# The value projection ahead of the key projection in the opening of a fused attention and feed-forward kernel

**Trace summary.** How to read it: one execution, slowest core, us unless ns; L and a number is a source line. 1 busy time by engine, 2 the same in 40 slices (tenths; PEclk the granted TensorE clock), 3 DMA queues, 4 the chain that set the end, 5 groups by cost and what they waited for, 6 DMA issues and landing times.

```text
span 1662.7 us, 26753 instructions; the slowest of 8 cores (1658.5 to 1662.7 us)
## 1 busy us (share of the span) xinstructions
PE 1628.9 (98%) x8368; PEld 764.0 (46%) x8368; DVE 1094.4 (66%) x1757; ACT 808.6 (49%) x1443; POOL 171.1 (10%) x91
## 2 busy tenths in 40 slices
PE   4999999999999999999999999999999999999999
PEld 2455555555555444444444444444444444444444
DVE  5545565665567776676866767677586766867664
ACT  6556666666666634434344343444435344343440
POOL 0000000000000111020111211111020110201101
PEclk9999999999999999999999999999999999999999
DMA  7545765765332333322332333223323233233322
GB/s 240 180 101 128 138 142 124 138 145 123 94 102 87 83 103 92 92 91 80 115 90 81 104 81 114 79 81 96 98 89 87 96 93 103 85 88 102 92 71 72
DMA packets 92905, 174.71 MB, mean 105 GB/s; under 512 B 5472, under 2 KB 66912, under 8 KB 91744
## 3 DMA queue, kind: packets, MB, share of 16 engines
q1 hardware_dynamic: 82368, 162.52, 33.0%
q0 software_dynamic: 10400, 10.49, 5.5%
HBM read 131.05 MB, written 52.43 MB: 110 GB/s over the span
## 4 chain that ended last, share of the span: by engine, by line
PE 94%; DMA 2%; DVE 2%; ACT 1%; issue 1%; SPq 0%; DVEq 0%; ACTq 0%
PE B L269 13%; PE B L357 13%; PE B L198 13%; PE B L343 13%; PE B L329 13%; PE B L183 12%; PE B L295 12%; PE B L210 2%; PE B L169 2%; DMA x_tm<-x 1%; DMA ae<-rec 1%; PE B L303 1%; PE B L316 0%; DVE B L614 0%; DVE qm L578 0%
## 5 line engine op out<-in xcount | busy, mean ns | idle before, releaser
L847 POOL TENSOR_TENSOR xb<-xb,bo_bc 128x1024 f32<-128x1024 f32 x64 | 159.4, 2491 | 1096.8 <-DMA xb<-x 936.9
L183 PE MATMUL B<-WT_wk,XF 128*128 128x512 bf16 x1024 | 242.9, 382 | 1.8 <-DVE WT_wk L379 1.8
L198 PE MATMUL B<-WT_wv,XF 128*128 128x512 bf16 x1024 | 240.9, 379 | 1.7 <-DVE kf_tm L430 1.7
L343 PE MATMUL B<-WT_wvf,k_act 128*128 128x512 bf16 x1024 | 239.3, 379 | 0.0
L329 PE MATMUL B<-WT_wr,xr 128*128 128x512 bf16 x1024 | 239.3, 379 | 0.0
L816 ACT ACTIVATE th<-B 128x512 f32<-128x512 f32 x128 | 76.1, 595 | 324.0 <-PE B L329 206.4
L295 PE MATMUL B<-xk,WT_wkf 128*128 128x512 bf16 x1024 | 227.4, 379 | 0.0
L269 PE MATMUL B<-XF,WT_wq 128*128 128x512 bf16 x1024 | 224.1, 379 | 0.0
L788 ACT ACTIVATE ae<-ae 128x512 f32<-128x512 f32 x128 | 80.1, 630 | 190.0 <-DVE ae L595 190.0
L430 DVE SCALAR_TENSOR_TENSOR kf_tm<-B,ae 128x512 bf16<-128x512 f32 x128 | 88.4, 691 | 113.1 <-ACT ae L683 112.1
L198 PEld LDWEIGHTS B<-WT_wv,XF 128*128 128x128 bf16 x1024 | 99.7, 98 | 122.0 <-issue 3.6
(11 more groups left out here) (73 smaller groups left out, 1765.9 us busy)
## 6 DMA issues: line engine op xcount, KB each, us to landing
x_tm<-x SPq DMA_DIRECT2D x64, 512.0 KB, 4.8
xb<-x SPq DMA_DIRECT2D x64, 512.0 KB, 3.6
y<-xb SPq DMA_DIRECT2D x63, 512.0 KB, 2.7
xnt<-XF SPq DMA_DIRECT2D x16, 1024.0 KB, 7.6
ae<-rec SPq DMA_DIRECT2D x64, 256.0 KB, 5.5
XF<-xnt SPq DMA_DIRECT2D x14, 1056.0 KB, 8.1
wst<-wk SPq DMA_DIRECT2D x4, 1024.0 KB, 10.3
wst<-wv SPq DMA_DIRECT2D x4, 1024.0 KB, 18.0
```

The lines of the kernel that those rows point to most:

```text
L183: m = pe.matmul(PS[b][:, :], XF[q][:, c, ts], WT["wk"][:, c, HS[h]], start=(c == 0), stop=(c == NCH - 1))
L198: m = pe.matmul(PS[b][:, :], XF[q][:, c, ts], WT["wv"][:, c, HS[h]], start=(c == 0), stop=(c == NCH - 1))
L343: m = pe.matmul(PS[2 + par][:, :], k_act[:, c, gs], WT["wvf"][:, c, HS[par]], start=(c == 0), stop=(c == NCH - 1))
L847: gp.tensor_tensor(xb[ga % 3], xb[ga % 3], bo_bc, ALU.add).then_inc(sem["gp_xb"], 1)
```

**Timings so far.**

| What | Value |
|---|---|
| time, median of 3 runs | 1665.56 us (1663.37 to 1805.75) |
| the profiled execution's own time | 1664.8 us |
| its span on the slowest core | 1662.7 us |
| TensorE (PE) busy | 1628.9 us, 98% |
| VectorE (DVE) busy | 1094.4 us, 66% |
| ScalarE (ACT) busy | 808.6 us, 49% |
| share of TensorE in the chain that ended last | 94% |
| TensorE busy from 0 to 30 us | 10.96 of 30 us |
| TensorE busy from 30 to 50 us | 13.90 of 20 us |
| TensorE busy from 50 to 80 us | 28.27 of 30 us |
| TensorE busy from 80 to 175 us | all of it |

**Reference program.**

```python
xn = _layernorm(x, axis=-1)
x = x + attention(xn) + ffn(xn)

# attention: 16 heads, linear
q, k, v = heads(xn @ wq.T), heads(xn @ wk.T), heads(xn @ wv.T)
qf, kf = elu(q) + 1.0, elu(k) + 1.0
k_sum = sum(kf, axis=-2)
denom = sum(qf * k_sum, axis=-1) + 1e-06
kv = einsum('bhsd,bhse->bhde', kf, v)
out = (einsum('bhsd,bhde->bhse', qf, kv) / denom) @ wo.T + bo

# feed-forward: x_prev is xn moved by one token
xr, xk = mu_r * xn + (1 - mu_r) * x_prev, mu_k * xn + (1 - mu_k) * x_prev
ffn = sigmoid(xr @ W_r.T) * (square(relu(xk @ W_k.T)) @ W_v.T)
```

**Modification.** The opening takes wv's two halves first and then wk's. The weights are loaded and cast in that order. The first v halves of the 8 groups are evacuated by VectorE with one copy, the second v halves by ScalarE as before. Both engines' programs for the opening are put in a new order, with the statistics of groups 8 and 9 inside the last k pass. The groups from 8 on keep their order.

```diff
         def k_half(gg, h):
...
-            if 4 <= n < 2 * NS:
+            if n < 4:
+                pe.wait_ge(*v_done(2 * NS - 4 + n))
+            elif n < 2 * NS + 2:
                 pe.wait_ge(sem["dv_kf"], n - 3)
-            elif 2 * NS <= n < 2 * NS + 2:
-                pe.wait_ge(sem["ac_v"], n - 3)
...
         def kv(gg):
...
             pe.wait_ge(sem["dv_kf"], job(gg, 1) + 1)
-            pe.wait_ge(sem["ac_v"], job(gg, 1) + 1)
+            if gg == 0:
+                pe.wait_ge(*v_done(NS - 1))
+            pe.wait_ge(*v_done(job(gg, 1)))
...
@@ tensor, the opening
                 if h == 0:
                     pe.wait_ge(sem["dv_xt"], gg + 1)
-                k_half(gg, h)
-
-                if h == 0 and gg == 1:
-                    x_transposes(2)
-                    x_transposes(3)
-                if h == 0 and 2 <= gg <= 5:
+                v_half(gg, h)
+
+                if h == 0 and gg + 2 < NS:
                     x_transposes(gg + 2)
         for h in range(2):
             weight_half(2 + h)
             for gg in range(NS):
-                v_half(gg, h)
+                k_half(gg, h)
                 if h == 1 and gg == 4:
                     x_transposes(NS)
                 if h == 1 and gg > 0:
                     kv(gg - 1)
...
@@ vector
+        def v_evacuate(gg):
+
+            dve.wait_ge(sem["pe_v"], gg + 1)
+            dve.tensor_copy(v_tm[gg][:, 0:4, 0:128],
+                            PS[gg % 4][:, :].rearrange("p (n w) -> p n w",
+                                                       w=128)).then_inc(sem["dv_v"], 1)
...
-        k_min(0, 0)
-        stats(3)
         apply(2)
-        k_feature(0, 0)
-        apply(3)
-        x_evacuate(2)
-        for gg in range(1, NS):
-            k_min(gg, 0)
+        for gg in range(NS):
             if gg + 3 < NS:
                 stats(gg + 3)
+            v_evacuate(gg)
+            if gg + 3 < NS:
+                apply(gg + 3)
             if gg + 2 < NS:
                 x_evacuate(gg + 2)
-            k_feature(gg, 0)
-            if gg + 3 < NS:
-                apply(gg + 3)
             if gg == 5:
                 w_cast(2)
             if gg == 6:
                 w_cast(3)
-        for gg in range(NS):
-            k_min(gg, 1)
-            k_feature(gg, 1)
-            if gg in (1, 2, 5, 7):
-                w_cast({1: 4, 2: 5, 5: 6, 7: 7}[gg])
-        for gg in (8, 9):
-            stats(gg)
-            apply(gg)
+        w_cast(4)
+        w_cast(5)
+        for h in range(2):
+            for gg in range(NS):
+                k_min(gg, h)
+                k_feature(gg, h)
+                if h == 0 and gg in (4, 6):
+                    w_cast(4 + gg // 2)
+                if h == 1 and gg in (1, 4):
+                    stats(8 + gg // 4)
+                if h == 1 and gg in (2, 5):
+                    apply(8 + gg // 5)
...
@@ scalar
-        sums(3)
         rstd(2)
-        k_exp(0, 0)
-        rstd(3)
-        for gg in range(1, NS):
-            if gg + 3 < NS:
-                sums(gg + 3)
+        for gg in range(3, NS):
+            sums(gg)
+            rstd(gg)
+        w_cast(2)
+        w_cast(3)
+        for gg in range(NS):
+            v_evacuate(gg, 1)
+            if gg in (1, 3):
+                w_cast(4 + gg // 2)
+        for gg in range(NS):
             k_exp(gg, 0)
-            if gg + 3 < NS:
-                rstd(gg + 3)
+            if gg in (2, 3):
+                w_cast(4 + gg)
             if gg == 5:
-                w_cast(2)
-            if gg == 6:
-                w_cast(3)
+                sums(8)
         for gg in range(NS):
             k_exp(gg, 1)
...
-        for gg in range(NS):
-            v_evacuate(gg, 0)
...
+            if gg in (0, 3):
+                sums(9 + gg // 3)
+            if gg in (1, 4):
+                rstd(8 + gg // 4)
```

More of the change, by code:

```diff
@@ L25 @@
     "dv_wc", "dv_mean", "dv_tmp", "dv_nv", "dv_nmr", "dv_xn", "dv_xt",
-    "dv_kmin", "dv_kf", "dv_ext", "dv_pad", "dv_mr", "dv_mk", "dv_kvt", "dv_p",
+    "dv_kmin", "dv_kf", "dv_v", "dv_ext", "dv_pad", "dv_mr", "dv_mk", "dv_kvt", "dv_p",
     "dv_qmin", "dv_qf", "dv_eps", "dv_rc", "dv_rec", "dv_qn", "dv_u", "dv_w", "dv_y",
@@ L151, in job, with v_done @@
         return NS * h + gg if gg < NS else 2 * gg + h
+    def v_done(n):
+        return (sem["dv_v"], n + 1) if n < NS else (sem["ac_v"], n + 1 - NS)
     def slot(gg):
@@ L189, in v_half @@
             ts = slice(16 + gg % GPT * 128, 144 + gg % GPT * 128)
[L190 to L195, removed]
+            if 4 <= n < 2 * NS:
+                pe.wait_ge(*v_done(n - 4))
+            elif 2 * NS <= n < 2 * NS + 2:
+                pe.wait_ge(sem["dv_kf"], n - 1)
+            elif n >= 2 * NS + 2:
+                pe.wait_ge(*v_done(n - 2))
             b = n % 4 if n < 2 * NS else 2 + h
@@ L266, in tensor @@
                 else:
-                    pe.wait_ge(sem["ac_v"], 2 * NGG - 3 + dc)
+                    pe.wait_ge(*v_done(2 * NGG - 4 + dc))
                 for c in range(NCH):
@@ L378, in w_cast @@
             cs = slice(4 * (i % 2) + 2, 4 * (i % 2) + 4)
-            dve.tensor_copy(WT["wk" if i < 4 else "wv"][:, cs, HS[i // 2 % 2]],
+            dve.tensor_copy(WT["wv" if i < 4 else "wk"][:, cs, HS[i // 2 % 2]],
                             wst[i // 2][:, cs, :]).then_inc(sem["dv_wc"], 1)
@@ L650, in w_cast @@
             cs = slice(4 * (i % 2), 4 * (i % 2) + 2)
-            act.activation(WT["wk" if i < 4 else "wv"][:, cs, HS[i // 2 % 2]],
+            act.activation(WT["wv" if i < 4 else "wk"][:, cs, HS[i // 2 % 2]],
                            wst[i // 2][:, cs, :], AF.Identity).then_inc(sem["ac_wc"], 1)
@@ L719, in scalar @@
         sums(2)
-        sums(3)
         rstd(2)
-        k_exp(0, 0)
-        rstd(3)
-        for gg in range(1, NS):
-            if gg + 3 < NS:
-                sums(gg + 3)
+        for gg in range(3, NS):
[8 more added lines that the diff above has]
+        for gg in range(NS):
             k_exp(gg, 0)
-            if gg + 3 < NS:
-                rstd(gg + 3)
+            if gg in (2, 3):
+                w_cast(4 + gg)
             if gg == 5:
-                w_cast(2)
-            if gg == 6:
-                w_cast(3)
+                sums(8)
         for gg in range(NS):
             k_exp(gg, 1)
-            if gg in (1, 2):
-                w_cast(3 + gg)
-        for gg in range(NS):
-            v_evacuate(gg, 0)
[L740 to L754, removed]
+            if gg in (0, 3):
+                sums(9 + gg // 3)
+            if gg in (1, 4):
+                rstd(8 + gg // 4)
         for gg in range(NS, NGG):
-            v_evacuate(gg - 1, 1)
+            if gg > NS:
+                v_evacuate(gg - 1, 1)
             if gg + 3 < NGG:
@@ L870, in load_w @@
             sp.dma_start(wst[i // 2][:, cs, :],
-                         w_h["wk" if i < 4 else "wv"][i // 2 % 2, :, cs, :]).then_inc(
+                         w_h["wv" if i < 4 else "wk"][i // 2 % 2, :, cs, :]).then_inc(
                 sem["d_w%d" % i], 16)
```

**After the run.** Change in run time: +0.84%.

The changed kernel takes 1677.04 us (median of 4 runs, 1676.38 to 1679.25) against 1664.46 us of the kernel before in the same comparison (median of 4 runs, 1662.61 to 1805.75): a ratio of 1.0084, 95% interval 1.0071 to 1.0097, or 12.6 us more by the two medians. In some runs two or more cores ran at a granted clock of 0.98 or less and the time was longer (1805.75 us above is one); the ratio and the medians of the experiments leave such runs out.

A forecast was written before the change was run, and what follows sets the result against it. TensorE was taken to bound the kernel, passing on all opening time. Chain 34.7, casts 1.2, statistics 3.0, row sums 2.4 and transposes 0.8 us gave 8 us lost, the 2.4 gain counted: 1673 us, range 1665 to 1678.

The forecast's parts named there:

- forecast sum of 8 us: Opening up to group 8's k half: 8 us lost in all, the 2.4 us gain already counted.
- the gain of the earlier start: Start of the second pass: near 44.8 us instead of 47.16, a gain of 2.4 us.
- this chain: Opening's k passes: minimum, exponential, feature in series, sixteen k halves in a row at 2.17 us, 34.7 us.
- TensorE has no slack later: After the opening: TensorE works nearly without a gap, so time gained or lost before row group 8 passes to the end.
- The step: Evacuating one k half in the opening: 2.17 us in series, against 1.73 us of matmuls.
- 1.2 us for casts: Opening's k passes: two weight casts add 1.2 us to the chain.
- 3.0 for statistics and normalisation: Opening's k passes, VectorE: two rounds for groups 8 and 9 add 3.0 us, the scaling alone 0.81 each.
- 2.4 for row sums: Opening's k passes, ScalarE: three row sums of 2.3 us, 1.5 of each fitting beside an exponential, add 2.4 us.
- group 8's k half to begin at 102.6 us: End of the opening: chain ends at 101.8, group 8's transposes add 0.8; start near 102.6 us instead of 94.69.
- The wait of 1.56 us for a cast: TensorE after the first pass: the 1.56 us wait for a cast of the second weight half goes away.
- The other 0.8: Before the last normalisation of the first pass: about 0.8 us of VectorE work is taken away.
- The case against the forecast: Opening's k passes: four PSUM banks and freed VectorE absorb the chain, only the gain stays, about 1663 us; no separate chance.

**Why the prediction was right about the way and wrong about the size.**

The main cause of the 12.6 us is the serial evacuation of a k half, minimum on VectorE, exponential on ScalarE, feature on VectorE, 2.17 us a step against 1.73 us of matmuls, sixteen times in a row with no v half left to hide it. With the next minimum issued during the exponential, kv moved one group later and the last two weight casts placed earlier, the same order of v and k took 1666.8 us instead of 1677.0, and the opening, measured from the last two halves of its first pass to group 8's k half, shrank by 10.2 of the 10.9 us that the change had added. Neither of the two smaller edits alone gained anything: 1679.7 us with kv later, 1677.8 with the casts earlier. The forecast sum of 8 us failed in three terms: it put the gain of the earlier start too high, and VectorE's idle time before the last pass and TensorE's clock at nothing.

- The prediction said that the time comes from this chain and is passed on whole, since TensorE has no slack later. Both hold. The step measured 2.17 us, as forecast, and two cores whose only loss was the opening ended later by that loss alone (1671.0 and 1671.1 us against a median core of 1659.5 before).
- It priced the work that the change puts between the steps at 1.2 us for casts, 3.0 for statistics and normalisation, 2.4 for row sums. These measured 1.2, 3.1 and 1.9. Together with the chain that is 40.9 of the 43.3 us that VectorE needed.
- It took group 8's k half to begin at 102.6 us. It began at 105.98 (core 0). Of these 3.4 us, 1.1 come from the gain of 2.4 us by which the second pass was to start earlier: it was 1.3 us (about 45.8, by the unbroken run of matmuls, instead of 47.16). The wait of 1.56 us for a cast did go. The other 0.8, VectorE work ahead of the last normalisation, brought only 0.26: the normalisation begins 1.71 us after its statistics instead of 1.97, since it then waits for ScalarE's rstd, the reciprocal deviation. That is lost again at once, because the change moved VectorE's copy of the transposes before (XF) behind the normalisation, and the next transposes wait for that copy: they begin 1.56 us after the normalisation instead of 1.07. And rstd of group 2 now stands ahead of the row sums of group 3, which begin 3.77 us after group 2's on every core, where they began 2.5 to 3.5 after; from group 2's sums to group 7's it is 18.9 us on every core, before 18.2 to 18.3 on five and 18.9 to 19.2 on three.
- Another 2.2 us were put at nothing: VectorE idle before the first minimum of the last pass. The forecast let the k halves of that pass lie ready, and did not see that their last cast stood behind seven features, so that TensorE stood still for 5.3 us and restarted at half clock. With the casts moved forward alone the kernel took 1677.8 us, no less: TensorE then stood still for the first feature instead, and restarted just as slowly. With the chain covered, moving the same casts was worth 4.5 us (1671.2 to 1666.8).
- A term for TensorE's clock was missing from the sum. The k half after the standstill took 3.58 us instead of 1.73, which is 1.85 of those 2.2 us. Group 8's halves, which set the pace themselves, took 1.4 to 2.9 us longer on five of the eight cores, and the slowest core counts. On it group 8's k half began 11.3 us later than on the slowest core before, the clock there cost 1.7 more, and its wait for the normalised q in phase two, 1.9 us, is 0.8 less than the 2.7 of the kernel before: together the 12.3 us between the two spans (1675.0 and 1662.7), within 0.1. After the same waits the low clock hits some cores and not others, so that this share of the 12.6 us is in part chance.
- The case against the forecast, that four PSUM banks would absorb the chain, failed: the chain lags by 0.44 us per half for sixteen halves, 7 us, and by 6.2 more where work is put in, while kv in the last pass has to wait for each feature (0.3 to 1.1 us each time), so that the banks only put the lag off.

The Trainium skill ("Perfetto Trace Analysis", Optimization Strategy) advises finding the gaps of the engine that is optimised for, naming the instruction that ended each, and making that start sooner or finish faster. Here that step, taken at the largest gap of the k passes alone, gained nothing: the gap of 5.29 us named a cast, and with the cast earlier a gap of 5.46 us stood before kv instead, since the engine that issued the cast was itself the slower one.

**What to carry to other kernels.**

When halves are reordered, write down for each pass what the evacuating engine needs per half, in series, and compare it with the matmuls that pass has; a pass of one kind alone loses the cover that the next kind gave. Before moving a late instruction that a trace names as releaser, ask whether its engine or another wait right behind it would hold TensorE just as long; here the earlier casts gained nothing by themselves (1677.8 for 1677.0 us) and 4.5 us once the minima were issued ahead, which (with kv one group later) had gained 5.8. Issuing the next minimum before the present feature brought the step of 2.17 us down to TensorE's own 1.73 in the first k pass, without any engine doing less.

**What the runs showed of the hardware.**

Some waits of TensorE cost more than their length. After the standstill of 5.3 us in the changed kernel the granted clock was 0.50, the 1.2 GHz level, from 79.5 to 81 us on all eight cores, and 16 matmuls of 128x512 took 5.29 to 6.50 us where 3.62 is seen at 1.00. With the next minimum issued ahead and the casts late, after a wait of 2.64 us four of eight cores took 6.75 to 7.03 us for 24 matmuls and the other four 5.34. At group 8, after the same waits on every core, five of eight restarted slowly in the changed kernel. The wait of 1.56 us in the kernel before was followed by a clock of 1.00. The Trainium skill ("TensorE: Matmul & The Clock Gate", Part 1: The HAM clock gate) says of this that "the default state is throttled, and activity releases the throttle"; the rows above agree, 0.50 after the standstill and 1.00 once it had worked again. It also says that the number of slow matmuls at the start of one kernel varies from run to run; what the rows here show is that the cores of one execution fall on either side after the same wait.
